# One half-looked-up table becomes wholly gathered, and the layers of a tile stand between the gather blocks of the next

**Profiler page.** One profiled execution on the slowest core, in us unless ns is written; L12 is line 12 of the kernel. 1 busy time (PEld: TensorE's weight loads), 2 busy tenths in 40 slices (PEclk: granted clock), 3 DMA queues, 4 the chain that ended last, 5 costly groups with the idle time before them and its releaser, 6 DMA issues.

```text
span 105.3 us, 3635 instructions
## 1 busy us (share of the span) xinstructions
PE 96.7 (92%) x1571; PEld 82.3 (78%) x1571; DVE 60.4 (57%) x123; ACT 51.2 (49%) x99; POOL 69.1 (66%) x73
## 2 busy tenths in 40 slices
PE   3999997979999999999999998999999899769991
PEld 3855565748888888998999887997999698658980
DVE  6499887699999998699641025233025502007232
ACT  6476589499969739905006060531323523313210
POOL 6777878877877778777877777777777777000000
DMA  1899999998399999212212221122212121100000
GB/s 21 220 325 322 328 359 347 341 359 277 91 234 368 335 247 252 73 44 50 56 56 50 56 56 50 50 64 64 58 51 56 50 56 50 31 0 0 6 0 1
DMA packets 8288, 14.36 MB, mean 136 GB/s; under 512 B 2082, under 2 KB 4622, under 8 KB 8273
## 3 DMA queue, kind: packets, MB, share of 16 engines
q1 hardware_dynamic: 6289, 10.07, 30.8%
q0 software_dynamic: 1984, 4.07, 14.4%
HBM read 14.13 MB, written 0.00 MB: 134 GB/s over the span
## 4 chain that ended last, share of the span: by engine, by line
PE 70%; POOL 9%; DVE 6%; issue 6%; ACT 3%; DMA 2%; POOLq 0%; DVEq 0%; ACTq 0%
PE ps L823 11%; PE ps L847 11%; POOL rows L289 9%; PE ps L772 9%; PE ps L775 8%; PE ps L792 6%; PE ps L814 6%; PE ps L796 6%; PE ps L898 6%; PE ps L840 3%; DMA rows<-in_gather_tables,index 2%; PE ps L905 2%; ACT hi L376 2%; PE ps L835 2%; DVE onehot L553 1%
## 5 line engine op out<-in xcount | busy, mean ns | idle before, releaser
L289 POOL DMA_INDIRECT rows<-in_gather_tables,index x62 | 67.4, 1088 | 19.1 <-issue 17.7
L772 PE MATMUL ps<-onehot,hi 128*128 128x512 f32 (+4 forms) x60 | 23.0, 390 | 1.5 <-DVE onehot L553 1.0
L775 PE MATMUL ps<-onehot,lo 128*128 128x512 f32 (+4 forms) x60 | 22.9, 385 | 0.7 <-DVE lo L536 0.5
L425 ACT ACTIVATE feat<-ps 128x384 f32<-128x384 f32 (+2 forms) x17 | 8.6, 506 | 23.9 <-PE ps L814 23.8
L553 DVE TENSOR_SCALAR onehot<-ids_rep,row_no 128x1024 fp32r<-128x1024 int32 (+2 forms) x29 | 17.4, 645 | 3.3 <-POOLq L294 2.0
L792 PE MATMUL ps<-onehot,hi 128*128 128x256 f32 (+1 forms) x64 | 16.5, 295 | 0.3 <-DVE onehot L569 0.2
L796 PE MATMUL ps<-onehot,lo 128*128 128x256 f32 (+1 forms) x64 | 15.7, 282 | 0.0
L772 PEld LDWEIGHTS ps<-onehot,hi 128*128 128x128 f32 (+2 forms) x60 | 11.3, 189 | 5.3 <-DVE onehot L553 3.1
L775 PEld LDWEIGHTS ps<-onehot,lo 128*128 128x128 f32 (+2 forms) x60 | 11.3, 188 | 4.4 <-DVE lo L536 2.9
L536 DVE TENSOR_TENSOR lo<-raw,hi 128x1024 fp32r<-128x1024 f32 (+3 forms) x15 | 14.3, 966 | 0.8 <-POOLq L294 0.4
L823 PE MATMUL ps<-feat 128*32 128x26 f32 x1024 | 13.5, 194 | 1.2 <-issue 0.9
(11 more groups left out here) (56 smaller groups left out, 91.1 us busy)
## 6 DMA issues: line engine op xcount, KB each, us to landing
raw<-in_tbl SPq DMA_DIRECT2D x8, 448.0 KB
ids_rep<-in_ids_oh SPq DMA_DIRECT2D x4, 512.0 KB, 6.7
rows<-in_gather_tables,index POOLq DMA_INDIRECT x62, 3.7
w_pairs_sb<-in_w_pairs SPq DMA_DIRECT2D x1, 702.0 KB
raw<-in_tbl SPq DMA_DIRECT2D x2, 320.0 KB, 4.5
raw<-in_tbl SPq DMA_DIRECT2D x2, 256.0 KB
w_dense_sb<-in_w_dense SPq DMA_DIRECT2D x1, 512.0 KB
w_sb<-in_w SPq DMA_DIRECT2D x1, 512.0 KB, 10.3
```

The lines of the kernel that those rows point to most:

```text
L289: pool.indirect_dma_start(out=rows[:, u % ROW_BUFS, m, :], out_offset=None, in_=gather_tables, in_offset=bass.IndirectOffsetOnAxis(ap=inde ...
L772: nc.tensor.matmul(out, hi[0:k, RING_AT[i] + c], matrix, start=(c == 0), stop=False)
L775: last = nc.tensor.matmul(out, lo[0:k, RING_AT[i] + c], matrix, start=False, stop=(c == CHUNKS[i] - 1))
```

**Timings so far.**

| | before |
|---|---|
| time, median of 3 runs (lowest, highest) | 106.28 us (106.17, 106.29) |
| time of the profiled execution | 107.15 us, its span 105.3 us |
| TensorE (PE) busy | 96.7 us, 92% |
| GpSimd (POOL) busy | 69.1 us, 66% |
| VectorE (DVE) busy | 60.4 us, 57% |
| ScalarE (ACT) busy | 51.2 us, 49% |
| gathers, count and mean ns of one | 62, 1088 |
| GpSimd idle ahead of gathers | 19.1 us, of which "issue" 17.7 us |
| DMA moved | 14.36 MB |

**Computes.**

```python
e = jnp.stack([tbl_f[ids[:, f]] for f in range(26)], axis=1)          # 512 x 26 x 128
combined = jnp.concatenate([dense[:, None, :], e], axis=1)            # 512 x 27 x 128
interactions = jnp.einsum('bfd,bgd->bfg', combined, combined)
z = jnp.concatenate([dense, interactions[:, iu, ju]], axis=1)         # 351 pairs, triu k=1
h = jnp.concatenate([z, dense], axis=1)                               # 607 columns, as in W_top1
h = jnp.maximum(h @ W_top1 + b_top1, 0.0)                             # -> 512
h = jnp.maximum(h @ W_top2 + b_top2, 0.0)                             # -> 256
y = h @ W_top3                                                        # -> 1
```

**Modification.** Table 5 is no longer looked up. Ten tables are looked up by all four tiles, and sixteen are gathered by all four, which makes 64 gathers in place of 62. Each is a block gather: four tables for 32 samples. The wide units are gone, a tile has four units of 4 gathers, and the last unit is split into 3 and 1 as before. The row buffers are 6 of 4 gathers (7 of 4 before). The slots fill 27 columns and the memsets of the padding columns are gone; the Gram product reads 26 stationary columns where it read 32. In TensorE's program, layers 1 to 3 of a tile stand between the Gram products of the blocks of the next, and ScalarE and VectorE follow that order. The host's index layout changes alike.

```diff
-ONEHOT = [2, 0, 5, 3, 4, 9, 10, 17, 18, 20, 22]
-SHARED = 1
+ONEHOT = [2, 0, 3, 4, 9, 10, 17, 18, 20, 22]
 NOH = len(ONEHOT)
-ROWS = [1000] + [1250] * 2 + [1000] * 8
-GROUPS = [(0,), (1, 2), (3, 4), (5, 6)]
-PAIRS_OF_LAST = [(7, 8), (9, 10)]
+ROWS = [1000, 1250] + [1000] * 8
+GROUPS = [(0,), (1,), (2, 3), (4, 5)]
+PAIRS_OF_LAST = [(6, 7), (8, 9)]
 LAST = PAIRS_OF_LAST[0] + PAIRS_OF_LAST[1]
 HALF_B = B // 2
-CHUNKS = [8] + [10] * 2 + [8] * 8
+CHUNKS = [8, 10] + [8] * 8
 LAST_K = [rows - P * (chunks - 1) for rows, chunks in zip(ROWS, CHUNKS)]
...
 HALF_START = [GROUP_START[-1], GROUP_START[-1] + LAST_CHUNKS]
-PIECES = [[(0, 2), (2, 4), (4, 8)]] + [[(0, 5), (5, 10)]] * 2 + [[(0, 8)]] * 8
+PIECES = [[(0, 2), (2, 4), (4, 8)], [(0, 5), (5, 10)]] + [[(0, 8)]] * 8
 PIECE_ORDER = [(i, k) for g in GROUPS + PAIRS_OF_LAST for k in range(len(PIECES[g[0]])) for i in g]
 OH_BUFS, ID_BUFS = 8, 3
-SPREAD = 3
+SPREAD = 2
...
 
 GATHERED = [t for t in range(TABLES) if t not in ONEHOT]
-GATHERED.insert(3, ONEHOT[SHARED])
 NGA = len(GATHERED)
-NWIDE = 4
...
 LOOKUPS = ONEHOT
 
-LAST_SLOT = LAST[0] - 1
...
-DENSE_SLOT = NOH - 1
-DMAS = NGA // PER_DMA - 1
+DENSE_SLOT = NOH
+DMAS = NGA // PER_DMA
...
-WIDE_SLOT = DENSE_SLOT + 1
-GATHER_SLOT = WIDE_SLOT + NWIDE
-SHARED_SLOT = WIDE_SLOT + NWIDE - 1
...
-UNIT_DMAS = [NWIDE, NWIDE, NWIDE - 1, NWIDE - 1]
-assert DMAS == NWIDE - 1
-ROW_BUFS = 7
+GATHER_SLOT = DENSE_SLOT + 1
+ROW_BUFS = 6
...
@@ -114,9 +107,8 @@
 
 UNITS = []
 for tile in range(TILES):
-    UNITS.append((tile, None, 0, UNIT_DMAS[tile]))
     for r in range(R):
-        UNITS.append((tile, r, NWIDE + r * DMAS, DMAS))
+        UNITS.append((tile, r, r * DMAS, DMAS))
 tile, r, first, count = UNITS.pop()
...
 
-    return NU if (t, r) == (TILES - 1, R - 1) else t * (R + 1) + r + 2
+    return NU if (t, r) == (TILES - 1, R - 1) else t * R + r + 1
...
@@ -279,7 +257,6 @@
                                pattern=[[-1, P]], channel_multiplier=1).then_inc(ident_ready, 1)
             pool.iota(row_no_i[:, 1, 0:9], pattern=[[1, 9]], base=0, channel_multiplier=9).then_inc(row_no_i_ready, 1)
             pool.iota(row_no_i[:, 1, 9:10], pattern=[[1, 1]], base=9 * P, channel_multiplier=1).then_inc(row_no_i_ready, 1)
-            pool.memset(pads(0, 1), 0.0).then_inc(pad_ready, 1)
             pool.wait_ge(index_ready, 1)
...
-                    if sum(unit[3] for unit in UNITS[:u]) + m < PACED:
+                    if DMAS * u + m + 1 <= PACED:
                         pool.engine_nop().then_inc(gathers_issued, 1)
...
-                if r is None:
-                    out = feat[:, t, :, :, WIDE_SLOT:WIDE_SLOT + count].rearrange("d q s f -> d (q s) f")
-                    step = nc.scalar.activation(out, ps_unit[u % 2][:, 0:count * P].rearrange("d (f b) -> d b f", f=count),
-                                                ACT.Copy)
-                else:
-                    slot = GATHER_SLOT + (first - NWIDE - r * DMAS) * PER_DMA
-                    out = (feat[:, t, r * E:(r + 1) * E, :, slot:slot + count * PER_DMA]
-                           .rearrange("d e s f -> d (e s) f"))
-                    step = nc.scalar.activation(out, ps_unit[u % 2][:, 0:count * P].rearrange("d (f b) -> d b f", b=BLOCK),
-                                                ACT.Copy)
+                slot = GATHER_SLOT + (first - r * DMAS) * PER_DMA
+                out = feat[:, t, r * E:(r + 1) * E, :, slot:slot + count * PER_DMA].rearrange("d e s f -> d (e s) f")
+                step = nc.scalar.activation(out, ps_unit[u % 2][:, 0:count * P].rearrange("d (f b) -> d b f", b=BLOCK),
+                                            ACT.Copy)
...
+            pack_tile(0)
+            unit_evacuate(6)
+            last_evacuate(1, 0, 0, HALF_B)
+
             unit_evacuate(7)
-            unit_evacuate(8)
-            pack_tile(0)
-            unit_evacuate(9)
-            last_evacuate(1, 0, 0, HALF_B)
-
-            unit_evacuate(10)
             h1_first_half(0)
             pack_tile(1)
+            h2_first_half(0)
+            unit_evacuate(8)
+            unit_evacuate(9)
+            h1_first_half(1)
+            h2_first_half(1)
+            unit_evacuate(10)
             unit_evacuate(11)
-            h2_first_half(0)
+            pack_tile(2)
+            h1_first_half(2)
             unit_evacuate(12)
             unit_evacuate(13)
-            h1_first_half(1)
+            h2_first_half(2)
             unit_evacuate(14)
-            pack_tile(2)
-            h2_first_half(1)
             unit_evacuate(15)
             unit_evacuate(16)
-            h1_first_half(2)
-            unit_evacuate(17)
...
-            one_hots(1, 0, 1)
+            one_hots(1, 0, 2)
             low_part(1, 0)
             let_gathers_in(5)
+            one_hots(1, 2, 5)
+            low_part(1, 1)
+            let_gathers_in(6)
+            one_hots(1, 5, 8)
+            let_gathers_in(7)
             low_part(2, 0)
-            one_hots(1, 1, 2)
-            let_gathers_in(6)
-            one_hots(1, 2, 4)
-            let_gathers_in(7)
-            one_hots(1, 4, 5)
-            low_part(1, 1)
+            one_hots(2, 0, 1)
...
-            last_one_hots(0, 6, 7)
-            low_part(9, 0)
+            last_one_hots(1, 2, 4)
             let_gathers_in(25)
-            last_one_hots(0, 7, 8)
-            low_part(10, 0)
-            let_gathers_in(27)
-            last_one_hots(1, 0, 8)
-            nc.vector.memset(pads(1, 2), 0.0).then_inc(pads_ready, 1)
-            nc.vector.memset(pads(2, TILES), 0.0).then_inc(pads_ready, 1)
+            last_one_hots(1, 4, 6)
+            let_gathers_in(26)
+            last_one_hots(1, 6, 8)
             dve.wait_ge(w1_landed, 48)
...
             h1_second_half(1)
+            h2_second_half(1)
+            y_evacuate(1)
             turn(2)
             pack_diagonals(2)
-            h2_second_half(1)
-            y_evacuate(1)
             zt_evacuate(2)
             h1_second_half(2)
+            h2_second_half(2)
+            y_evacuate(2)
             turn(3)
             pack_diagonals(3)
-            h2_second_half(2)
             zt_evacuate(3)
-            y_evacuate(2)
             h1_second_half(3)
...
-                        b = slice(HALF_B if i == SHARED else 0, B)
-                        matrix, out = onehot[0:k, (GROUP_START[g] + c) % OH_BUFS, j, b], ps_lookup[g][:, j, b]
+                        matrix = onehot[0:k, (GROUP_START[g] + c) % OH_BUFS, j]
                         if piece is not None:
                             pe.wait_ge(hi_ready, hi_order(i, piece))
-                        nc.tensor.matmul(out, hi[0:k, RING_AT[i] + c], matrix, start=(c == 0), stop=False)
+                        nc.tensor.matmul(ps_lookup[g][:, j], hi[0:k, RING_AT[i] + c], matrix, start=(c == 0), stop=False)
                         if piece is not None:
                             pe.wait_ge(lo_ready, hi_order(i, piece))
-                        last = nc.tensor.matmul(out, lo[0:k, RING_AT[i] + c], matrix,
+                        last = nc.tensor.matmul(ps_lookup[g][:, j], lo[0:k, RING_AT[i] + c], matrix,
                                                 start=False, stop=(c == CHUNKS[i] - 1))
                     last.then_inc(onehot_used, 1)
...
                     for s in range(S):
-                        last = nc.tensor.matmul(ps_gram_rows[t % 2][s * Q:(s + 1) * Q, q, 0:G1], feat[:, t, q, s, :],
+                        last = nc.tensor.matmul(ps_gram_rows[t % 2][s * Q:s * Q + G1, q, 0:G1], feat[:, t, q, s, 0:G1],
                                                 feat[:, t, q, s, 1:F], start=True, stop=True)
...
             gram_products(0, 3)
             last_lookup(1, 0, 6, 8)
+            unit_transpose(5)
+            last_lookup(1, 1, 0, 4)
+            pe.wait_ge(lookup_out, OUT_TILE[1])
+            gram_products(1, 0)
+            unit_transpose(6)
+            last_lookup(1, 1, 4, 8)
+            gram_products(1, 1)
+            zt_transpose(0)
+            gram_products(1, 2)
+            layer1_first_half(0)
             unit_transpose(7)
-            last_lookup(1, 1, 0, 2)
-            pe.wait_ge(lookup_out, OUT_TILE[1])
-            pe.wait_ge(pads_ready, 2)
+            layer1_second_half(0)
+            gram_products(1, 3)
+            layer2(0)
+            layer3(0)
             unit_transpose(8)
-            last_lookup(1, 1, 2, 4)
-            gram_products(1, 0)
-            gram_products(1, 1)
-            last_lookup(1, 1, 4, 6)
+            zt_transpose(1)
+            gram_products(2, 0)
+            layer1_first_half(1)
             unit_transpose(9)
-            last_lookup(1, 1, 6, 8)
+            layer1_second_half(1)
+            gram_products(2, 1)
+            layer2(1, 0, 1)
             unit_transpose(10)
-            gram_products(1, 2)
-            gram_products(1, 3)
-            zt_transpose(0)
-            layer1_first_half(0)
-            layer1_second_half(0)
```

(203 more changed lines are left out.)

**Estimate beforehand.** GpSimd's gathers and a nearly full TensorE were taken to set the end together. By gathers alone the gain was 1.6 us; since displaced TensorE work fits barely, it took 1.1: 105.2 us, range 103.6 to 106.7.

**Effect.** The edit cost 8.9% of the run time.

The changed kernel takes 116.99 us (median of four runs, 115.55 to 118.74), against 106.22 us for the kernel before beside it. The ratio is 1.0891, 95% interval 1.0827 to 1.0955. The forecast was 105.2 us. Two of the four runs, 117.94 and 118.74 us, had a mean granted TensorE clock of 0.971 and are left out of the ratio; the other two, at 1.000, took 115.55 and 116.04.

A forecast was written before the change was run, and what follows sets the result against it.

The forecast's parts named there:

- gathers that end 1.3 us later: GpSimd's end: two added gathers cost 2.5 us, 1.2 us comes back; the last starts near 89.4 instead of 88.11.
- a tail so much shorter: Behind the last landing: only transposes, eviction, one Gram block, turning and packing remain; zt 1.1 us earlier, layer 3 about 0.5 more.
- fits barely: TensorE ahead of the last landing: 3.4 us of displaced work fits into 2.2 us freed and 1.3 us later arrival.
- 2.2 us of freed TensorE time: TensorE's lookups: 20 fewer matmuls of 256 columns save 2.4 us, two more transposes give back about 0.2.
- strongest way to the other side: Slower case, chance 0.18: VectorE's relief gives nothing, order waits of interleaved layers hold TensorE; last gather at 90.6, 106.9 us.
- The last gather: End of GpSimd's gathers: starts near 89.4 instead of 88.11 and lands 2.56 us later, near 92.0.
- VectorE's relief: VectorE beside the gathers: smaller one-hots, one low part and padding memsets skipped; estimated to give 1.2 us back.
- each long VectorE operation stretches the gather beside it: GpSimd beside VectorE: a gather takes longer next to long VectorE work, as 1.67 us beside a memset against 0.94.
- The spacing of 1.25 us: GpSimd after VectorE's lookup work: one gather issued every 1.25 us, 28 gathers from 53.16 to 88.11.

**Why the prediction was wrong.**

The prediction was 105.2 us: gathers that end 1.3 us later, a tail so much shorter that the end still comes 1.6 us earlier, of which it took 1.1, and TensorE work that "fits barely" ahead of the last landing. Measured were 116.99 us, 1.0891 times the kernel before.

**The main cause: the new order of the calls.** With tables and gathers left as changed and only the old order from the first Gram product on put back, the kernel took 108.66 us. With the old tables and gathers and only the new order, it took 118.55 us, against 106.2 for the kernel before. So the order costs 8.3 us of the 10.8 on the new tables (116.99 less 108.66; by the ratios 1.0891 and 1.0224 it is 7.1 of 9.5) and 12.4 on the old, or 10.1 by the fastest run of that kernel, 116.34. The split of tables costs 2.4 in the old order. In the changed kernel TensorE reaches the last unit at 101.8 us, about 10 us behind its landing.

**How it costs: waits.** Ahead of the last unit TensorE idled 8.1 us, where the kernel before idled 1.2. In the new order a unit's transpose stands directly ahead of that unit's Gram product in four of the blocks, and each shows ScalarE's whole eviction, 0.72 us. The transpose back (zt) of tile 2 stands behind the last Gram block of that tile with little between, and waits 1.43 us for turning and packing. Layer 2 of tile 0 waits 1.54 us for VectorE. The eviction of the first unit of tile 3 stands behind an eviction of layer 1 in ScalarE's program, and costs 1.24. With each unit moved one block ahead of its use, and one Gram block moved ahead of the transpose back, idle time fell to 2.5 us and the kernel took 111.08 us.

**How it costs: work ahead of the landing.** That kernel is still 2.4 us behind the one with the old order. From the end of its lookups it has TensorE nearly full (33.4 of 35.8 us) and comes to the last unit at 98.2; with the old order TensorE has 28.5 us to do in the 30.6 us up to there and comes to it at 92.0. In the profiled executions (spans of 110.1 and 106.5 us) this stretch is 5.2 us longer and the tail behind it 2.6 us shorter; the other 1.0 of the 3.6 us between the two is lookups that end later, after a stretch of low clock. The old order keeps one Gram block, both halves of layer 2 and layer 3 for the time behind the last landing, where TensorE would otherwise wait for turning and packing. Drawing that work forward shortened the tail by 2.1 us only, in the changed kernel, and put about 3.4 us ahead of it (0.73, 2.05 and 0.60 by their durations).

**The step that failed** is "it fits barely": 3.4 us of displaced work against 2.2 us of freed TensorE time and 1.3 us of later landing. It compared sums of work and of room, and gave the waits between the calls nothing, though the diff shows each call's place. They were 8.1 us. The sum was off too: TensorE was busy for 32.7 us from 61.0 on, so even without one wait it would reach the last unit at 93.7, behind the landing at 92. With the 12.4 us tail that makes a span of 106.1 (an estimate), where the kernel before has 105.3, and with the 1.8 us by which this execution's time exceeds its span about 107.9 us: no gain even then. The prediction's strongest way to the other side named the order waits, but put the result at 106.9, which is 0.7 us over the kernel before. It never counted how many blocks would each wait for an eviction; the order cost 8.3 (7.1 by the ratios).

**The 2.2 us of freed TensorE time** did not become room. Over the whole span TensorE's busy time fell by 1.3 us (from 96.7 to 95.4). Lookup 1 ended 4.8 us earlier, then lookup 2 waited 1.93 us, and a late one-hot cost 1.05 at 40.7. The lookups end 0.5 us earlier than before, with four transposes and one Gram block less done on the way. At 0.11 us a transpose and 0.7 us a block that is 1.1 us of work put off for 0.5 us gained. Letting ScalarE split the third table ahead of two one-hots there changed nothing measurable: 117.97 us on the changed kernel, 108.87 on the one with the old order.

**What held.** The last gather was put near 89.4 us and started at 89.39. VectorE's relief was put at 1.2 of the 2.5 us, and shorter gathers gave back 1.2; that VectorE is the cause is argued from timing and was not tried alone. That each long VectorE operation stretches the gather beside it, as the prediction had it, is too strong: in the kernel before, the gather that ran from 49.93 to 50.87 us took only 0.94, though a memset of 1.12 us ran on VectorE from 50.37 on. The spacing of 1.25 us was read rightly, though from 53.16 to 88.11 there are 29 gathers and not 28. The tail does get shorter, by 2.1 us; forecast were 2.9, from a landing at 92.0 and an end at 103.7 against 14.6 us before. That gain counts only if TensorE is at the last unit when it lands, and it was 10 us late.

**What to carry to other kernels.**

Where engines run fixed programs, cost each call by its place: list what it needs, who makes that, and what its own engine does in between. A transpose, its eviction on another engine and the product that reads it need other work between them; without it each such block here waited 0.72 us. Work that fills the latency behind the last arrival is not a burden there: before drawing it forward, check that the engine ahead has room for it, by busy time from the last common point and not by what the change frees elsewhere.

**What the runs showed of the hardware.**

TensorE's granted clock fell in some executions of every kernel but the one before, which had not been in the forecast. In the kernel with transposes moved ahead it was 0.51 from 20.0 to 23.5 us, after a wait of 2.21 us that ended at 18.75. In the kernel with the old order on the new tables it was 0.56 from 92.8 to 96.2, after waits of 0.90 and 0.62 us. A wait alone doesn't bring it: the changed kernel's profiled execution had 18.8 us of idle time on TensorE, with single waits of 1.93 and 1.54 us, and kept 1.00 throughout. The Trainium skill, "TensorE: Matmul & The Clock Gate", section "What's actually happening", names two states of that clock, 1.2 and 2.4 GHz, set by how busy the engine has been. The means near a half fit the lower one.

The kernel before kept 1.00 or 0.999 in every run whose clock is on record. What a fall costs is seen where the same matmuls stand at either level: eight of layer 2 took 1.81 us and 1.16. It goes with scatter: the kernel with the new order on the old tables took 116.34 us at a mean of 0.985 and 119.98 at 0.942, and the changed kernel 115.55 and 116.04 at 1.000, 117.94 and 118.74 at 0.971. It isn't the only source of it, as the kernel before took from 105.80 to 107.56 us in the later runs at that steady clock.

The gathers kept a spacing of 1.25 us (0.94 busy and 0.30 idle) from the end of VectorE's long stretch of work on, in both kernels. That made the start of the last one easy to forecast.
